# Attention scores and weighted sums in runs of four key tiles, and an own tile's second feed-forward inside the third attention phase

### What does this kernel compute?

```python
x = x + 0.5 * ffn(_layernorm(x), gate_w, up_w, down_w, expert_weight, gamma, beta)
x = x + attn(_layernorm(x), Wq, Wk, Wv, Wo)         # causal, 16 heads of width 16
x = x + 0.5 * ffn(_layernorm(x), gate_w, up_w, down_w, expert_weight, gamma, beta)   # x: 1 x 2048 x 256

def attn(x, ...):
    scores = einsum('bhqd,bhkd->bhqk', Q, K) / sqrt(16)
    attn = softmax(where(causal, scores, -inf))
    return einsum('bhqk,bhkd->bhqd', attn, V) ... @ Wo.T

def ffn(h, ...):
    up = square(relu(h @ up_w))                     # 256 -> 1024
    routing_weights = top_k(h @ gate_w, 2)
    y = up @ down_w + (h @ expert_weight) * routing_weights.sum()
    return layernorm(y) * gamma + beta
```

### What does the change do?

The lists are rebuilt in runs of four steps: a run's four scores (with max pieces, values and other work put between them), then the four sums of the run before, without anything between them. The scores have banks 4 to 7 by their step; the late values leave that ring and use bank 0. The exponentials have eight buffers instead of six; the last four of them move from 36 KB to 44 KB after step 16, which leaves the place of `hT_own` free. The late max pieces are at two to six a run in runs 1 to 7, and four a run in runs 8 to 17 (before, they took one a step until about step 80). The second feed-forward of own tile 0 (`hid`, `hturn`, `moe`, `down`, `norm`) is put in runs 18 to 22, in banks 2 and 3; its last root is taken by GpSimd, not by ScalarE. Nothing that is computed changes.

```diff
--- before.py
+++ after.py
@@ -42,7 +42,7 @@
 YW = D + E
 PARTS = 6 * DH
 NSH = 3
-NPR = 6
+NPR = 8
 EPS = 1e-5
 QU = 4
 UW = I // QU
@@ -54,8 +54,7 @@
 TURN_B = 5
 PHASES = 3
 LATE = PHASES - 1
-RUN = 2
-LAG = 4
+RUN = 4
 LATE_TURN_BANK = 3
 
 
@@ -95,32 +94,28 @@
     order = []
     add = order.append
 
-    def maxima(f):
+    def maxima(*phases):
 
         steps, pieces, turns = [], 0, []
-        early = f == 0
-        for s, g, j, k in itertools.product(range(2 if early else 1), range(NG), range(G), range(1 if early else 2)):
-            steps.append(("max", G * g + j, s) if early else ("max", f, G * g + j, k))
-            pieces += 1
-            while turns and turns[0][0] <= pieces:
-                g1 = turns.pop(0)[1]
-                steps.append(("mturn", f, g1))
-                if f == LATE:
-                    steps.append(("scale_first", g1))
-            if s + k == 1 and j == G - 1:
-                steps.append(("top", f, g))
-                if f == LATE:
-                    steps.append(("factor", g))
-                turns.append((pieces + (TURN_AFTER if early else TURN_LATE), g))
-        for at, g in turns:
+        for f in phases:
+            early = f == 0
+            for s, g, j, k in itertools.product(range(2 if early else 1), range(NG), range(G), range(1 if early else 2)):
+                steps.append(("max", G * g + j, s) if early else ("max", f, G * g + j, k))
+                pieces += 1
+                while turns and turns[0][0] <= pieces:
+                    steps.append(("mturn", *turns.pop(0)[1:]))
+                if s + k == 1 and j == G - 1:
+                    steps.append(("top", f, g))
+                    if f == LATE:
+                        steps.append(("factor", g))
+                    turns.append((pieces + (TURN_AFTER if early else TURN_LATE), f, g))
+        for at, f, g in turns:
 
             steps += [("pause", f)] * (at - pieces) + [("mturn", f, g)]
-            if f == LATE:
-                steps.append(("scale_first", g))
             pieces = at
         return steps
 
-    early, late = maxima(0), maxima(1) + maxima(LATE)
+    early, late = maxima(0), maxima(1, LATE)
 
     def feed(rows, n, kind):
 
@@ -214,89 +209,87 @@
             add(("norm", v))
 
     steps = [(f, g, first_key(f) + n) for f in range(PHASES) for g in range(NG) for n in range(TILES)]
-    done = 0
-
-    def score(n):
-
-        nonlocal done
-        for i in range(done, done + n):
-            if i % RUN == 0:
-                for e in range(i, min(i + RUN, len(steps))):
-                    add(("s", e))
-            if i >= LAG:
-                add(("pv", i - LAG))
-                f, g, kt = steps[i - LAG]
-                at = kt - first_key(f)
-                if at == TILES - 1:
-                    add(("acc", f, g))
-                elif at == 1 and NG * f + g:
-                    add(("accT", f - (g == 0), (g - 1) % NG))
-                elif (f, g, at) == (1, 0, 3):
-                    add(("attT", 0))
-                elif (f, g, at) == (1, 0, 5):
-                    add(("proj", 0))
-                elif (f, g, at) == (1, 1, 3):
-                    add(("turn", "a", NC, 0))
-                    statistics("a", NC)
-        done += n
-
-    end = NC - 1
-    score(2)
-    values(end - 1, (0,))
-    add(("norm", NT - 1))
-    add(("stats", "b", end, TC - 1))
-    add(("mean", "b", end))
-    score(2)
-    values(end - 1, (1,))
-    add(("root", "b", end))
+    end, first, second = NC - 1, NC, NC + 1
+    runs = len(steps) // RUN
+    ended, scaled = [], set()
+
+    def put(what):
+
+        for e in what:
+            if isinstance(e, int):
+                feed(late, e, "max1")
+            elif e[0] == "stats" and e[2] == first:
+                statistics("a", first)
+            else:
+                add(e)
+
+    def settle():
+
+        while ended:
+            f, g = ended.pop(0)
+            add(("accT", f, g))
+        for g in range(NG):
+            if g not in scaled and ("accT", 1, g) in order and ("factor", g) in order:
+                scaled.add(g)
+                add(("scale_first", g))
+
+    def sums_of(n):
+
+        for e in range(RUN * n, RUN * n + RUN):
+            add(("pv", e))
+        f, g, kt = steps[RUN * n + RUN - 1]
+        if kt - first_key(f) == TILES - 1:
+            add(("acc", f, g))
+            ended.append((f, g))
+
+    def scores_of(n, *between):
+
+        for k in range(RUN):
+            put(between[k])
+            if k == RUN // 2:
+                settle()
+            add(("s", RUN * n + k))
+        put(between[RUN])
+        if n:
+            sums_of(n - 1)
+        put(between[RUN + 1])
+
+    scores_of(0, (), (("v", end - 1, 0),), (("norm", NT - 1), ("stats", "b", end, TC - 1), ("mean", "b", end)), (("v", end - 1, 1),),
+              (("root", "b", end),), ())
     feed(early, len(early), "max0")
-    feed(late, 2, "max1")
-    score(2)
-    values(end - 1, (2,))
-    score(2)
-    values(end - 1, (3,))
-    add(("rows", "b", end))
-    add(("turn", "b", end, 0))
-    score(2)
-    feed(late, 1, "max1")
-    add(("turn", "b", end, 1))
-    score(2)
-    feed(late, 1, "max1")
-    for w in range(KC):
-        add(("k", end, w))
-        score(2)
-    add(("k2", end, 0))
-    add(("k2", end, 1))
-    add(("stack", end))
-    for j in range(TC):
-        values(end, (j,))
-        score(1)
-        feed(late, 1, "max1")
-    while late:
-        score(1)
-        feed(late, 1, "max1")
-    score(len(steps) - done + LAG)
-    first, second = NC, NC + 1
+    scores_of(1, (), (("v", end - 1, 2),), (1,), (("v", end - 1, 3),), (1,), (("rows", "b", end),))
+    scores_of(2, (1,), (("turn", "b", end, 0),), (), (1,), (("turn", "b", end, 1),), (1,))
+    scores_of(3, (), (("k", end, 0),), (1,), (1,), (1,), (1,))
+    scores_of(4, (), (("k", end, 1),), (1,), (1,), (("k2", end, 0), ("k2", end, 1), ("stack", end), 1), (1,))
+    for n in (5, 6):
+        j = 2 * (n - 5)
+        scores_of(n, (1,), (("v", end, j),), (1,), (("v", end, j + 1), 1), (1,), (1,))
+    scores_of(7, (1,), (1,), (1,), (1,), (1,), (1,))
+    here = {9: {3: ("attT", 0)}, 10: {1: ("proj", 0)}, 11: {1: ("turn", "a", first, 0), 3: ("stats", "a", first, 0)}}
+    for n in range(8, 18):
+        between = [(1,), (), (1,), (1,), (), (1,)]
+        for k, e in here.get(n, {}).items():
+            between[k] += (e,)
+        scores_of(n, *between)
+    assert not late
+    scores_of(18, (), (), (("hid", 0, 0),), (), (("hid", 0, 1),), ())
+    scores_of(19, (), (), (("hturn", 0, 0),), (), (("hturn", 0, 1),), ())
+    scores_of(20, (), (), (("moe", NT),), (), (("down0", NT),), ())
+    scores_of(21, (), (), (("down", NT), ("root2", NT)), (), (), ())
+    scores_of(22, (), (), (("norm", NT),), (), (), ())
+    scores_of(23, (), (), (), (), (), ())
+    sums_of(runs - 1)
+    settle()
     add(("preroot",))
-    add(("hid", 0, 0))
-    add(("accT", LATE, NG - 1))
-    add(("hid", 0, 1))
     add(("attT", OT - 1))
-    add(("hturn", 0, 0))
     add(("proj", OT - 1))
-    add(("hturn", 0, 1))
     add(("turn", "a", second, 0))
-    add(("moe", NT))
     statistics("a", second)
     add(("hid", 1, 0))
     add(("hid", 1, 1))
-    add(("down0", NT))
+    add(("moe", NT + 1))
     add(("hturn", 1, 0))
     add(("hturn", 1, 1))
-    add(("down", NT))
-    add(("root2", NT))
-    add(("moe", NT + 1))
-    add(("norm", NT))
     add(("down0", NT + 1))
     add(("down", NT + 1))
     add(("root2", NT + 1))
@@ -320,18 +313,17 @@
 def psum_banks():
 
     rings = {"up": (2, 3), "k": (2, 3), "max0": (2, 3), "max1": (2, 3), "mturn": (2, 3), "down": (4, 5), "v": (4, 5), "moe": (6, 7), "max0m": (6, 7)}
-    used = {2: 0, 4: 0, 6: 0, 8: 0}
-    own = {"hid": 2, "hturn": 4, "moe": 6, "down": 7}
+    used = {2: 0, 4: 0, 6: 0}
+    own = {"hid": (2, 2), "hturn": (2, 4), "moe": (2, 6), "down": (3, 7)}
     banks = {}
     for e in ORDER:
         if e[0] in ("hid", "hturn"):
-            banks[e] = (own[e[0]] + e[2],)
+            banks[e] = (own[e[0]][e[1]] + e[2],)
         elif e[0] in ("moe", "down") and e[1] >= NT:
-            banks[e] = (own[e[0]],)
-        elif e[0] == "s" or e[0] == "v" and e[1] >= NC - 2:
-            banks[e] = (4 + used[8] % 4,)
-            used[8] += 1
-        elif e[0] == "mturn" and e[1] == 0:
+            banks[e] = (own[e[0]][e[1] - NT],)
+        elif e[0] == "s":
+            banks[e] = (4 + e[1] % RUN,)
+        elif e[0] == "mturn" and e[1] == 0 or e[0] == "v" and e[1] >= NC - 2:
             banks[e] = (0,)
         elif e[0] in rings:
             ring = rings[e[0]]
@@ -420,7 +412,8 @@
         K_late = [at(f"K{2 + k}", 88.0625 - 16 * k, [P, H, CH], BF16) for k in range(2)]
         relu = at("relu", 104.0625, [P, 2, CH], F32)
         pr = at("pr", 104.0625, [P, 4, G, P], F32)
-        pr_far = at("pr_far", 36.0625, [P, NPR - 4, G, P], F32)
+        pr_early = at("pr_early", 36.0625, [P, NPR - 4, G, P], F32)
```

(8 more changed lines are left out.)

### What did one profiled run look like?

The page is one execution under the profiler, slowest core; times in us unless marked ns, Lnnn a source line. Parts: engine busy times, 40 slices in busy tenths (PEclk is TensorE's granted clock), DMA queues, the critical chain, the costliest instruction groups (busy, mean ns, idle before and its releaser), DMA issues.

```text
span 279.1 us, 6017 instructions; the slowest of 8 cores (276.1 to 279.1 us)
## 1 busy us (share of the span) xinstructions
PE 259.3 (93%) x2292; PEld 199.7 (72%) x2292; DVE 178.2 (64%) x514; ACT 131.7 (47%) x295; POOL 43.2 (15%) x110
## 2 busy tenths in 40 slices
PE   7999999999989999999799989899999999879893
PEld 7988887879876788866488868675556454447782
DVE  0445579534767566887458996448977889952223
ACT  2377145962325762216751045564557554347520
POOL 5001200016000052000044531031111101120100
PEclk9999999999999999999999999999999999999998
DMA  5999111398860227700019820439200000000001
GB/s 119 349 215 190 71 33 46 93 195 193 133 113 1 75 71 145 127 0 2 0 29 205 153 40 2 115 115 186 43 4 2 2 2 2 0 4 4 2 0 38
DMA packets 15820, 21.76 MB, mean 78 GB/s; under 512 B 3056, under 2 KB 14064, under 8 KB 15408
## 3 DMA queue, kind: packets, MB, share of 16 engines
q1 hardware_dynamic: 15792, 21.38, 35.0%
HBM read 15.48 MB, written 3.80 MB: 69 GB/s over the span
## 4 chain that ended last, share of the span: by engine, by line
PE 66%; DVE 13%; SPq 6%; issue 5%; DMA 5%; ACT 4%; POOL 0%; DVEq 0%; ACTq 0%; POOLq 0%
PE ps L1176 23%; PE ps L1250 18%; PE ps L1364 7%; PE ps L1318 6%; DMA mask<-in_need_row 5%; PE ps L1348 5%; DVE ps L982 3%; PE ps L1308 2%; PE ps L1168 1%; SPq L616 1%; PE ps L1344 1%; DVE stat L1043 1%; DVE y L1041 1%; DVE yh L1049 1%; ACT relu L823 1%
## 5 line engine op out<-in xcount | busy, mean ns | idle before, releaser
L1250 PE MATMUL ps<-wd,hT 128*128 128x256 f32 x256 | 58.1, 380 | 0.0
L1176 PE MATMUL ps<-xT,wall 128*128 128x512 f32 x192 | 51.8, 415 | 0.7 <-DVE mxp L982 0.6
L1250 PEld LDWEIGHTS ps<-wd,hT 128*128 128x128 f32 x256 | 48.0, 190 | 6.2
L982 DVE CUSTOM_DVE_ANT_0 ps<-ps,mask 128x512 f32<-128x512 f32 x64 | 43.5, 702 | 2.8 <-PE ps L1318 2.6
L1176 PEld LDWEIGHTS ps<-xT,wall 128*128 128x128 f32 x192 | 35.9, 189 | 8.6 <-DVE mxp L982 0.9
L895 ACT ACTIVATE pr<-ps 128x512 f32<-128x512 f32 (+3 forms) x64 | 28.2, 498 | 19.9 <-PE ps L1348 19.6
L1318 PE MATMUL ps<-K,Q 128*128 128x512 bf16 (+1 forms) x64 | 24.7, 388 | 2.6 <-DVE mxp L982 0.9
L1348 PE MATMUL ps<-Q,K 128*128 128x128 bf16 (+6 forms) x384 | 26.2, 206 | 0.0
L1086 DVE TENSOR_REDUCE mxp<-ps 128x1 f32<-128x512 f32 x32 | 21.6, 689 | 6.8 <-PE ps L1318 6.3
L1176 PE MATMUL ps<-wall,xT 128*128 128x264 f32 (+1 forms) x132 | 24.7, 324 | 0.8 <-ACT moe L833 0.5
L1348 PEld LDWEIGHTS ps<-Q,K 128*128 128x128 bf16 x384 | 22.0, 98 | 4.4
(11 more groups left out here) (124 smaller groups left out, 379.1 us busy)
## 6 DMA issues: line engine op xcount, KB each, us to landing
k_parts_d<-parts SPq DMA_DIRECT2D x8, 384.0 KB, 3.1
K<-k_parts_d SPq DMA_DIRECT2D x4, 768.0 KB, 9.0
raw_x<-in_xT SPq DMA_DIRECT2D x8, 256.0 KB, 6.4
K<-ones SPq DMA_DIRECT2D x4, 512.0 KB, 5.9
K<-k_parts_d SPq DMA_DIRECT2D x4, 512.0 KB, 11.6
raw_u<-in_up_w SPq DMA_DIRECT2D x4, 256.0 KB, 6.4
wd<-in_down_w SPq DMA_DIRECT2D x1, 1024.0 KB, 8.6
x<-in_x SPq DMA_DIRECT2D x2, 512.0 KB, 8.0
```

The costliest lines, as they stand in the source:

```text
L982: return nc.vector.tensor_tensor_reduce(scores, scores, mask[:, first:first + w], 1.0, LOWEST, ALU.add, ALU.max, dst)
L1176: mm = nc.tensor.matmul(dst, lhs(a, k), rhs(b, k), start=(n == 0), stop=(n == 3 * len(chunks) - 1))
L1250: mm = nc.tensor.matmul(ps[:, bank_of(ring), 0:D], hid[:, i, P * j:P * j + P], wd[:, i, :], start=(i == 0), stop=(i == IC - 1))
```

### How fast was the old version?

| | |
|---|---|
| time, median of 3 | 282.23 us (279.72 to 282.74) |
| span of the profiled execution | 279.1 us (slowest core; all cores 276.1 to 279.1) |
| granted TensorE clock, both dies | 0.998 |
| TensorE busy | 259.3 us, 93% |
| VectorE busy | 178.2 us, 64% |
| ScalarE busy | 131.7 us, 47% |
| chain that ended last | TensorE 66%, VectorE 13% |
| VectorE busy, 170 to 190 us | 10.6 us of 20 |
| VectorE busy, 200 to 240 us | 33.3 us of 40 |
| end of the last step's sums | 255.4 us |
| one own tile's `hid` products in the tail | 3.03 us |
| one own tile's `hturn` turns and `moe` product in the tail | 0.87 and 0.72 us |

### What was expected?

From 167 us on TensorE was taken to bound the kernel, VectorE close behind. Terms -4 - 3 + 2.5 - 4 gave -8.5 us, cut to 7.5 for new waits of max pieces on two banks: 274.7 us, range 269.5 to 280.5.

### Faster or slower?

Run time went up by 2.9%.

The changed kernel takes 290.04 us (median; 289.78 to 291.76) against 282.23 us: 1.029 times the kernel before, with a 95% interval of 1.0227 to 1.0353. It is slower, and 9.5 us above the top of the forecast range.

A forecast was written before the change was run, and what follows sets the result against it.

The forecast's parts named there:

- The price of switching: TensorE in attention: fewer switches between kinds of matmul free some 16 us, not all of which reaches the end.
- each max piece beside scores: TensorE: a max piece costs 0.32 us before sums, 0.21 before scores; 64 x 0.11 = 7 us saved.
- each joined pair of sums: TensorE: about 32 pairs of sums no longer split, 0.12 us each, 4 us saved.
- the runs of four: TensorE: grouping four steps halves the remaining switches, about 24 x 2 x 0.1 = 5 us saved.
- Runs 8 to 17: Attention: save only about 4 us before VectorE, busy 9.36 us of 10 at its fullest, is full.
- Runs 0 to 7: Early attention: VectorE is half idle and gets more pieces; about 3 us saved.
- The feed-forward in phase three and out of the tail: Last attention stretch: 14.5 us plus 8.1 of feed-forward make 22.5 against 20, 2.5 us lost; tail 4 us shorter.
- The other side: Crowded max banks and exponentials eat TensorE's saving; feed-forward adds 8 us, tail returns 4: 286 us; slower by over 1%: 0.07.

The follow-up runs named there:

- the mended list: Changed kernel with the feed-forward back in the tail, plus the last chunk's rows put earlier and late max pieces moved away from the keys: 285.98 us, 1.016.

### Why was the prediction wrong?

The changed kernel was forecast 7.5 us faster and came out 7.8 us slower, 290.04 us after 282.23, ratio 1.029 (1.023 to 1.035). The main cause: TensorE's work was shortened, but its waits grew by more, because each late max piece ties TensorE to VectorE in a fixed order through two banks, and the new list puts more pieces, earlier, into stretches that other orders already hold. With the feed-forward put back in the tail, attention took 93.9 us instead of 91.6; TensorE was busy for 6.1 us less in it and idle for 8.4 us more, and it waited for VectorE for 10.6 us instead of 2.9. On top came 2.9 us for moving the feed-forward, and the rest, 2.6 us, goes with falls of TensorE's clock and some gaps that the profile doesn't explain.

- **The price of switching: right in kind, much too big in sum.** The prediction took 0.11 us off for each max piece beside scores and 0.12 us for each joined pair of sums, and came to 16 us with all terms. The unit prices hold: with one piece put back among the four sums, phase two grew by 0.26 us a run, where they give 0.22. But TensorE's busy time in attention fell by 6.1 us, not 16. The sum counted every one of the 64 pieces as if sums had followed it, where in the kernel before scores followed every other one (0.21 us then), so that half of those 7 us were not there to save. For the runs of four it took another 5 us; on the side of the sums the changed kernel's timeline shows 0.12 us a run (1.00 us for four steps instead of 2 x 0.56), about 3 us in 24 runs by this estimate. What the rest of the difference is wasn't measured.
- **Runs 8 to 17, forecast 4 us shorter: phase two became 3.9 us longer.** The prediction knew that VectorE was close to full (9.36 us of 10), and still let it give back time. In phase two it reduces 32 pieces instead of 27 and is busy for 30.0 us instead of 24.6, and TensorE, which was idle for 0.4 us there, is idle for 5.3. With its reductions cut to a quarter of their columns this phase fell from 34.6 to 29.5 us, below the 30.1 us of the kernel before with the same cut: here VectorE's reductions are what TensorE waits for, and the runs of four do save something once they are out of the way, 0.6 us.
- **Runs 0 to 7, forecast 3 us shorter: 7.5 us longer, the largest miss.** The failed step: VectorE was half idle there, so the prediction let it take more pieces at no cost. Of the 7.5 us, 2.5 are work of TensorE, as nine more pieces stand in this phase (32 after 23), and 5.1 are idle time. VectorE's idle time could not be filled at no cost, because it walks through one list in order: a piece is one more event that the next one has to stand behind. The last chunk's normalised rows came behind two max reductions, its turn waited 1.2 us for a third, and pieces behind the keys' products waited 1.5 us in all for VectorE's subtraction, which waited for ScalarE; in all, TensorE waited for VectorE for 5.9 us there instead of 1.4.
- **How far the cause of the 7.5 us is shown.** With the reductions cut to a quarter of their columns phase one took about 40.2 us (42.1 us less an unexplained gap of 1.9), against 36.0 in the kernel before with the same cut: their length makes a little under half of the 7.5 us, and some 4.2 us have another reason. The late values' move to bank 0, made alone in the kernel before, cost 0.9 us and left the kernel at 1.002. Taking eight pieces away from the keys and putting the rows first gave 4.7 us back at equal clock (45.6 us to 40.9), and phase three paid 3.4 us for the eight pieces that went there. Attention as a whole came out 1.9 us shorter on cores with equal clocks, but three cores had a gap of 2.1 to 2.5 us and a fall of the clock behind it, and so the kernel was no faster (1.016 of before, and 1.013 without this). What the list's remaining differences cost one by one wasn't measured, so how the 7.5 us divide between order, work and length of the reductions stays in part open.

How the orders cling together is seen in the timeline of the changed kernel; L962 makes the normalised rows, L1082 reduces a max piece, L1164 is the turn:

```profile
170.02 1.05 POOL L731 TENSOR_TENSOR rs<-rs,power 128x4 f32<-128x4 f32 x1
...
173.68 0.69 DVE L1082 TENSOR_REDUCE mxp<-ps 128x1 f32<-128x512 f32 x1 [0.75 <-PE ps L1314]
174.29 1.37 DVE L962 TENSOR_SCALAR xn<-x,mv,rs 128x256 f32<-128x256 f32 x4
...
177.63 0.68 DVE L1082 TENSOR_REDUCE mxp<-ps 128x1 f32<-128x512 f32 x1
178.46 0.63 PE L1164 MATMUL ps<-ident,xn 128*128 128x128 f32 x4 [1.19 <-DVE mxp L1082]
```

VectorE was idle for 0.75 us ahead of the reduction at 173.68, waiting for a piece that TensorE had only just made, and the rows behind it had been ready to start since GpSimd's roots (the first line, done at 171.07 us). The Trainium skill, PSUM — Partial Sum Buffer, section Engine vs sequencer instructions, calls the queues of ScalarE and VectorE strict FIFO and says that matmuls start and complete in program order; by these rows, the trace agrees.

- **The feed-forward in phase three and out of the tail: sized about rightly, but the move was a loss by itself.** The prediction put the last runs at 14.5 us bare and 8.1 us for the feed-forward, 22.5 in all, and the tail at 4 us less. Measured were 15.0 us bare, 6.8 for the feed-forward, 21.8 in all, and 3.9 us less in the tail at full clock. So moving it lost 2.9 us, as the prediction's own 8.1 and 4 would have said. It set the 22.5 us against the same runs of the kernel before, which still held max pieces, and so booked only 2.5 us as lost: phase three did get 2.3 us shorter (24.1 to 21.8), but because its pieces had gone to phases one and two, which paid for them.
- **The clock was left out.** With the first tile's products gone, TensorE was busy for only 0.50 us of 2 after the last sums on the slowest core, and on seven of eight cores the granted clock then fell to 0.50 (1.2 GHz), so that the tail took 17.3 to 19.7 us. The 18 matmuls of the second tile took 5.48 us, and 3.75 before. With unused matmuls in the gaps the clock stayed at 1.00 there, the tail was 16.0 us on all cores, and the kernel took 1.023 times before instead of 1.029; the intervals of these two overlap, but on seven of eight cores the tail is shorter. The Trainium skill, TensorE: Matmul & The Clock Gate, section Part 1: The HAM clock gate, says that the throttled state is the default and that activity lifts it; the trace agrees: on the slowest core the clock was 0.50 from 272 to 278 us and 0.95 in the next 2 us, once the long products ran. The clock also fell in phase one, on six cores between 164 and 182 us. The last chunk's first turn started 10.7 to 11.0 us after the first exponential on the five cores where it had fallen by then, and 9.6 us after it on the other three. None of the 24 profiled cores with the old order of the list (the kernel before, with its reductions cut, and with its values in bank 0) had such a fall in phase one; which of the new waits brings it on wasn't measured.
- **The other side, as the prediction named it** (max banks crowded, the feed-forward adds 8 us, the tail gives back 4: 286 us, with 7% for slower) was the mechanism that came true in the main (TensorE's waits grew by more than its work shrank, 8.4 us after 6.1; the feed-forward cost 6.8, and the tail gave back 3.9), 4 us too low and given far too small a chance. Two of its conditions stood in the profile of before: VectorE busy for 9.36 us of 10, and only two banks for the pieces.

By stretches the result adds up: +7.5 and +3.9 in phases one and two, -2.3 in phase three, -3.9 in the tail is +5.2 us at full clock. For the other 2.6 us the runs show falls of the clock and gaps: averaged over the cores 1.3 us in phase one (a fall of the clock on six cores, a gap of 0.9 to 1.1 us on three) and 2.2 us in the tail (up to 3.7, none on one core).

### What carries over to other kernels?

Time saved on an engine that trades buffers with another engine, in order, counted here only up to the partner's pace: before regrouping the work of the busiest engine, sum the partner's work for each stretch and look at what stands behind each hand-over in both queues. Moving work from a tail into a phase that is nearly full costs most of its length there (6.8 us of 8.1 here) and wins only what was on the chain in the tail (3.9 us). Ask of such a move what it brings by itself, apart from what else was taken out of the phase. And a tail made of short products with waits between can lose the clock once the work that filled the waits is moved away; look at the granted clock core by core. Compare two kernels on cores with the same clock: here the mended list looked 3.5 us better in phase one when a core at full clock was set against a core with a fall, and was 4.7 us better at equal clock.

### What did the runs show of the hardware?

The granted clock went to 0.50 some two to five microseconds behind the last sums on seven of eight cores, though TensorE was never without work for long: on the slowest core it was busy for 0.50 and 1.54 us of each 2 us from 268 to 272 us, in which the fall came, and its longest wait was 1.06 us. It went back to 1.00 only when the long products had begun. The share of busy time alone doesn't foretell it: one core was busy for 0.93 to 1.05 us of each 2 from 262 to 268 us and kept 1.00. With 45 matmuls of 128 columns in the gaps the clock stayed at 1.00 on all eight cores, and the chain got no longer (the tail was 16.0 us, as on the one core that had kept its clock without them).

A bf16 product of 512 columns took 0.32 us to the start of the next matmul where float32 sums with 17 columns of weights followed, and 0.21 to 0.22 us where bf16 scores followed. The sums of one step took 0.34 us alone, and 0.25 us each in a group of four steps.

TensorE stood still for 0.9 to 3.8 us without waiting for anything that the profile names, on one core between the last two of a row of 32 sums; this was seen near the end of phase one on all eight cores of the changed kernel with short reductions, on three of eight of the changed kernel itself, and early in phase two on three of eight of the kernel with the mended list. In a timeline it shows as a wait for `issue`.
